# Router logits in the seam between two pairs: normed rows stationary, expert columns streamed

### What does this kernel compute?

```python
h = tok(x); h = concat([h, txt], axis=1)              # 64 x 228 x 256
h = h + attn(layernorm(h))                            # 16 heads, bias by distance, MLP 256-1024-256
xt = layernorm(h).reshape(N, 256)                     # N = 14592
scores = softmax(xt @ Wr, axis=-1)                    # the router: 256 x 8
G, idx = top_k(scores.T, N * 2 / 8)                   # 3648 tokens for each expert
out = h + scatter_add(G * expert_mlp(xt[idx]))
```

### What does the change do?

The router leaves attention. For pair `i - 2` it is done in the seam of iteration `i`. PE turns `xn2` (`pe_x2T`, eight transposes) into `SC[1]` behind `tok2`, and behind `pe_yT` it computes the logits (`pe_logits`): for each tile of 114 rows and each half of the 256 features, the turned rows `xsT` are stationary and the eight columns of `wr` are streamed, so that the result is 114 x 8 by tokens. The copy to `logitsT` and the last transposes are not there any more. ACT does its two copies to `xsT` ahead of those to `yT`. DVE copies the logits (`router_out`) behind `tail`. Four semaphores of their own (`x2_turned`, `x2_copied`, `router_made`, `router_copied`) take the place of the counts of bank `G[0]`; the scores of group 1 wait for `router_copied`. `logits` gets four tiles in front, and `xn2` is zeroed once, since the first seam has no pair `i - 2`.

With it, slots move: the third piece of `w2` from slot 3 to 4, two steps of block 0 of `next`, and block 1 of `next` from two steps each at slots 28, 29 and 30 to one each at 22, 24, 26, 27, 29 and 30. The first piece of `w2` waits for two blocks of `hT`, and the next three for two more each, where the first one waited for the last two.

```diff
@@ banks
-            "body": (body[0] + BANKED["turn"] + BANKED["router"] + [("next", 1)], body[1] + [("next", 0)]),
+            "body": (body[0] + BANKED["turn"] + [("next", 1)], body[1] + [("next", 0)]),
@@ pe_scores
+            if g == 1 and not first:
+                pe.wait_ge(router_copied, j)
@@ pe_w2
                 if n == 0:
-                    for m in range(MC - 2, MC):
+                    for m in range(2):
+                        part.wait_evacuated(pe, "w1", m)
+                if n in (1, 2, 3):
+                    for m in range(2 * n, 2 * n + 2):
                         part.wait_evacuated(pe, "w1", m)
@@ SLOTS
-        for n, slot in enumerate((0, 1, 3, 4, 5, 6, 7, 8, 9, 10)):
+        for n, slot in enumerate((0, 1, 4, 4, 5, 6, 7, 8, 9, 10)):
             SLOTS[slot].append(("w2", range(6 + n, 7 + n)))
-        for slot, work in ((17, ("yq", 0)), (20, ("yq", 1)), (21, ("x2T", 0)), (22, ("x2T", 1)), (23, ("rtT", 0)),
-                           (24, ("rtT", 1)), (26, ("rt", 0))):
+        for slot, work in ((17, ("yq", 0)), (20, ("yq", 1))):
             SLOTS[slot].append(work)
-        for m, steps in ((0, {11: 1, 12: 1, 13: 1, 16: 1, 18: 1, 19: 1}), (1, {28: 2, 29: 2, 30: 2})):
+        for m, steps in ((0, {11: 1, 12: 1, 13: 1, 15: 1, 16: 1, 18: 1}), (1, {22: 1, 24: 1, 26: 1, 27: 1, 29: 1, 30: 1})):
@@ the new functions on PE
+        def pe_x2T(j):
+            pe.wait_ge(xn2_done, j + 2)
+            for c in range(KC):
+                for t in range(NT):
+                    last = pe.transpose(SC[1][:, c, t * T:(t + 1) * T], xn2[:, t, c * 128:(c + 1) * 128], ident[0:T, 0:T])
+                last.then_inc(x2_turned, 1)
+
+        def pe_logits(j):
+
+            wait_standing(pe, x2_copied, KC * (j + 2))
             for t in range(NT):
+                for c in range(KC):
+                    last = pe.matmul(SC[1][0:T, 0, t * NE:(t + 1) * NE], xsT[:, c, t * T:(t + 1) * T], wr[:, c, :],
+                                     start=c == 0, stop=c == KC - 1)
+            last.then_inc(router_made, 1)
@@ PE, iteration
                 pe_tok2(part, i, 1)
+                pe_x2T(i - 2)
                 pe_yT(part, i - 1)
+                pe_logits(i - 2)
                 pe_wo(part, i - 1)
@@ ACT, exps
-                    if not first and g == 12:
-                        for c in range(KC):
-                            x2_transposed(part, c)
@@ ACT, iteration
+                x2_transposed(i - 2)
                 yT_evacuate(part)
@@ DVE, masked_probs
-                    if not first and g == 13:
-                        router_transposed(part)
-                    if not first and g == 14:
-                        router_out(part, j - 1)
@@ DVE, iteration
                 tail(part, i - 1)
+                router_out(i - 2)
                 front_b(part, i)
@@ POOL, start
+            pool.memset(xn2[:, :, :], 0.0)
```

More of the change, by code:

```diff
@@ L107, in sem @@
             return ctx.enter_context(nc.semaphore(name))
-        logits = sb("logits", [T, NTILES, NE])
+        logits_all = sb("logits", [T, NT + NTILES, NE])
+        logits = logits_all[:, NT:, :]
         ident = sb("ident", [128, 128])
@@ L261, in early_fusion_kernel @@
         ln2_stats, xn2_done = sem("ln2_stats"), sem("xn2_done")
+        x2_turned, x2_copied, router_made, router_copied = (
+            sem("x2_turned"), sem("x2_copied"), sem("router_made"), sem("router_copied"))
         h1_stored, xn2_stored = sem("h1_stored"), sem("xn2_stored")
@@ L306, in early_fusion_kernel @@
                       [("tok1", 1), ("tok2", 1)] + BANKED["front"][1] + BANKED["qkv"][1] + BANKED["qkT"] + [("next", 0)]),
-            "body": (body[0] + BANKED["turn"] + BANKED["router"] + [("next", 1)], body[1] + [("next", 0)]),
-            "final": (body[0] + BANKED["turn"] + BANKED["router"], body[1]),
-            "last": (BANKED["after"][0] + w1_blocks(0, 0, MC) + [("w2", 0), ("w2", 1)] + BANKED["router"],
+            "body": (body[0] + BANKED["turn"] + [("next", 1)], body[1] + [("next", 0)]),
+            "final": (body[0] + BANKED["turn"], body[1]),
+            "last": (BANKED["after"][0] + w1_blocks(0, 0, MC) + [("w2", 0), ("w2", 1)],
                      BANKED["after"][1] + w1_blocks(1, 0, MC)),
@@ L531, in pe_slot @@
                     pe_turn(part, j, work[1])
[L532 to L540, removed]
+                elif work[0] == "w2" and part.kind != "first":
+                    pe_w2(part, work[1])
         def pe_attention(part, j):
@@ L585, in pe_y2T @@
                 pe_transposes(part, ("y2T", c), lambda t: y2[:, t, c * 128:(c + 1) * 128])
[L587 to L606, removed]
+        def pe_x2T(j):
[6 more added lines that the diff above has]
+            wait_standing(pe, x2_copied, KC * (j + 2))
             for t in range(NT):
-                last = pe.transpose(part.g("rt", 0)[0:T, t * NE:(t + 1) * NE], logitsT[:, t * T:(t + 1) * T],
-                                    ident[0:NE, 0:NE])
-            pe_block(part, ("rt", 0), last)
+                for c in range(KC):
+                    last = pe.matmul(SC[1][0:T, 0, t * NE:(t + 1) * NE], xsT[:, c, t * T:(t + 1) * T], wr[:, c, :],
+                                     start=c == 0, stop=c == KC - 1)
+            last.then_inc(router_made, 1)
         RING = [G[0], G[1], SC[0][:, 0, :], SC[0][:, 1, :], SC[1][:, 0, :], SC[1][:, 1, :], Y[1]]
@@ L839, in _ @@
             pe_w2(part, range(16))
-            for c in range(KC):
[L841 to L844, removed]
+            pe.wait_ge(router_copied, PAIRS)
+            pe_x2T(PAIRS - 1)
+            pe_logits(PAIRS - 1)
             pe.wait_ge(score_ready, 2)
@@ L1070, in yT_evacuate, with x2_transposed @@
                     act_evacuate(part, ("yT", c), yT[:, c, :])
-            def x2_transposed(part, c):
-                act_evacuate(part, ("x2T", c), xsT[:, c, :])
+            def x2_transposed(j):
+                for c in range(KC):
+                    wait_standing(act, x2_turned, KC * (j + 1) + (c + 1))
+                    act.copy(xsT[:, c, :], SC[1][:, c, 0:W]).then_inc(x2_copied, 1)
             act.wait_ge(consts_in, 16 * (6 + NE + KC))
@@ L1108, in _ @@
             relu(part, range(4))
-            for c in range(KC):
-                x2_transposed(part, c)
+            x2_transposed(PAIRS - 1)
             act.wait_ge(shifted, 1)
@@ L1369, in mlp_stats, with router_out @@
                 stats(hy, mv2, ln2_stats)
[L1371 to L1377, removed]
-                dve.tensor_copy(dst, part.g("rt", 0)[0:T, 0:NT * NE].rearrange(
-                    "p (t e) -> p t e", e=NE)).then_inc(evacuated[part.bank("rt", 0)], 1)
+            def router_out(j):
+                wait_standing(dve, router_made, j + 2)
+                at = NT * (j + 1)
+                dst = logits_all[:, at:at + NT, :] if isinstance(j, int) else logits_all[:, bass.ds(at, NT), :]
+                dve.tensor_copy(dst, SC[1][0:T, 0, 0:NT * NE].rearrange("p (t e) -> p t e", e=NE)).then_inc(router_copied, 1)
             def tail(part, j):
@@ L1439, in _ @@
             mlp_stats(part)
-            router_transposed(part)
-            router_out(part, j)
-            part.wait_evacuated(dve, "rt", 0)
+            router_out(j)
+            dve.wait_ge(router_copied, PAIRS + 1)
             dve.wait_ge(h1_stored, 16 * (PAIRS + 1))
```

7 lines of the change are left out of this document (4 added, 3 removed).

### What does the profiler show before the change?

The page is one execution under the profiler, slowest core; times in us unless marked ns, Lnnn a source line. Parts: engine busy times, 40 slices in busy tenths (PEclk is TensorE's granted clock), DMA queues, the critical chain, the costliest instruction groups (busy, mean ns, idle before and its releaser), DMA issues. The chain is left out here.

```text
span 4520.5 us, 76799 instructions
## 1 busy us (share of the span) xinstructions
PE 3966.2 (88%) x26370; PEld 2347.5 (52%) x26370; DVE 2400.7 (53%) x4843; ACT 2034.7 (45%) x3373; POOL 1716.0 (38%) x1366
## 2 busy tenths in 40 slices
PE   2699999999899899999989989726999999999998
PEld 1455555555555555555555555414555555555554
DVE  3455555555555555555545555366555555555554
ACT  0344444444444444444434444223555655565654
POOL 1132223323222232332223232103766666666666
PEclk8799999999999999999999999857999999999999
DMA  7422212222221222222122120071333233333233
GB/s 114 76 38 37 47 32 41 42 36 38 35 47 34 40 43 33 38 35 47 34 40 47 30 43 15 17 190 42 56 51 64 46 63 64 47 63 63 46 46 46
DMA packets 302872, 222.26 MB, mean 49 GB/s; under 512 B 111524, under 2 KB 290182, under 8 KB 302710
## 3 DMA queue, kind: packets, MB, share of 16 engines
q1 hardware_dynamic: 183550, 157.86, 18.2%
q0 software_dynamic: 107264, 62.29, 8.9%
q10 hardware_dynamic: 11896, 0.05, 0.2%
HBM read 117.43 MB, written 63.57 MB: 40 GB/s over the span
## 5 line engine op out<-in xcount | busy, mean ns | idle before, releaser
L1395 DVE TENSOR_TENSOR pr<-pr,bias_t 114x684 f32<-114x684 f32 x512 | 439.0, 869 | 235.5 <-ACT pr L1027 231.0
L1574 DVE SCALAR_TENSOR_TENSOR hTs<-hTe,scales,hTs 128x456 f16<-128x456 f32 x514 | 322.6, 687 | 446.6 <-ACT hTs L1141 446.6
L505 PE MATMUL G<-w2m,hT 128*114 128x256 f32 x2048 | 521.9, 391 | 42.0 <-ACT hT L1066 22.2
L1744 POOL DMA_INDIRECT out_dram<-contrib,idx_cur x256 | 515.5, 2014 | 103.8 <-issue 77.4
L1027 ACT ACTIVATE pr<-SC 114x684 f32<-114x684 f32 x512 | 376.2, 742 | 368.5 <-PE SC L442 368.2
L900 PE MATMUL SC<-xgT,ws 128*128 128x456 f16 x2316 | 469.7, 358 | 0.0
L1737 POOL DMA_INDIRECT xg<-xn_rows,idx_cur x264 | 419.4, 1589 | 117.1 <-issue 60.0
L490 PE MATMUL G<-yT,w1m 128*128 128x456 f32 x1024 | 412.3, 551 | 10.5 <-ACT yT L973 10.5
L505 PEld LDWEIGHTS G<-w2m,hT 128*114 128x114 f32 x2048 | 338.0, 178 | 126.3 <-ACT hT L1066 43.4
L370 PE MATMUL G<-img,w1t 128*128 128x392 f32 x768 | 311.6, 523 | 51.0 <-DMA b2t<-in_L_tok_b_dram 50.1
L1675 POOL TENSOR_TENSOR rstd<-mv,ln_eps 114x4 f32<-114x4 f32 x32 | 7.0, 218 | 906.0 <-DVE mv L1264 906.0
(11 more groups left out here) (230 smaller groups left out, 6928.0 us busy)
## 6 DMA issues: line engine op xcount, KB each, us to landing
raw<-in_x_dram SPq DMA_DIRECT2D x192, 196.0 KB, 6.2
img<-turned SPq DMA_DIRECT2D x384, 98.0 KB, 2.8
we<-in_L_ffn_W_dram SPq DMA_DIRECT2D x34, 1024.0 KB, 7.6
out_dram<-hy SPq DMA_DIRECT2D x32, 456.0 KB
xn_rows<-xn SPq DMA_DIRECT2D x32, 456.0 KB
xg<-xn_rows,idx_cur POOLq DMA_INDIRECT x264, 3.8
out_dram<-contrib,idx_cur POOLq DMA_INDIRECT x256, 5.4
bias_by_distance<-pr SPq DMA_DIRECT2D x1, 3241.9 KB, 37.4
```

The source lines that it names most:

```text
L505: last = pe.matmul(part.g("w2", b)[0:T, at:at + D], hT[:, m, t * T:(t + 1) * T], w2m[:, m, :], start=m == 0, stop=m == MC - 1)
L1395: dve.tensor_tensor(pr[g % 4][:, :, :], pr[g % 4][:, :, :], bias_t[:, 2 * pair:2 * pair + 2, :], ALU.mult).then_inc(probs_done, 1)
L1574: dve.scalar_tensor_tensor(hTs[:, 1, m, :], hTe[:, m, :], scale_at(scales, 2, e), hTs[:, 0, m, :], ALU.mult, ALU.subtract).then_inc(h_spli ...
L1744: pool.indirect_dma_start(out=out_rows, out_offset=bass.IndirectOffsetOnAxis(ap=idx_cur[k4][:, t:t + 1], axis=0), in_=contrib[k][:, t, :], ...
```

### How long did it take before?

| | us |
|---|---|
| median of 3 runs | 4518.1 |
| the runs | 4512.38, 4518.1, 4521.21 |
| profiled execution | 4522.34 |
| its span, first to last instruction | 4520.5 |
| busy in the span: PE, DVE, ACT, POOL | 3966.2, 2400.7, 2034.7, 1716.0 |
| first `tok2` of pair 1 to first `tok2` of pair 31 (30 periods) | 2620.02 |

### What was expected?

PE bounds the kernel, with the router a knot in attention. A period was to be 87.33 - 4.9 - 1.9 - 0.8 + 0.7 = 80.4 us; 31 x 6.9 = 214 gave 4304, plus 6 for clock falls 4310 us, range 4280 to 4385.

### Did it help?

The edit saved 4.7% of the run time.

| | before | after |
|---|---|---|
| median of the runs, us | 4519.66 (4 runs) | 4299.74 (4 runs, 4297.36 to 4301.84) |
| ratio after / before | | 0.9526 [0.9507, 0.9544] |
| profiled execution, its span, us | 4522.34, 4520.5 | 4297.36, 4295.6 |
| 30 periods (`tok2` of pair 1 to `tok2` of pair 31), us | 2620.02 | 2417.17 |
| one period, us | 87.33 | 80.57 |

Read the clock first: the page's slices of the span of after, and the busy time by stretch (start:end length, busy and count of PE, PEld, DVE, ACT, POOL, then the granted clock). The slices alone do not tell: a 9 stands for 90% or more, and where the clock was 0.97 the slices of before show the same 9s. The stretches do.

What follows compares the result with a forecast made beforehand.

Steps and rivals of the forecast that it cites:

- tail of attention: From the scores before the router to `tok2`: 8.84 us for 13.77 once the router leaves, 4.9 us less a period.
- clock: In attention, without the router's 1.58 us idle, PE's clock holds: 1.9 us less a period.
- third piece of `w2`: Moved from slot 3 to 4, it saves 0.58 us idle and about 0.2 of changeover: 0.8 us a period.
- finer waits at the head of `w2`: They remove 0.72 us of waiting for `hT`, but `qkT` then waits for DVE's `qkp` anyhow: credited nothing.
- (a): In the seam, eight transposes of `xn2` behind `tok2` fill 0.84 us of PE idle: cost 0 to 0.16, taken 0.
- (c): Logits in the seam before `wo`: 16 loads 105 ns apart, 1.68 us; cost 0.7 us a period, 0 to 1.9.
- The upper end: Logits in the seam at 178 ns apart without overlap, costing 1.9 us: the run some 37 us later.
- the 6 us for a clock that falls in one seam in six: Allowance added to 4304 us for clock falls in about one seam in six, giving 4310 us.
- the main case: The whole run lands at 4280 to 4340 us; chance 0.63.
- Rival 1: Clock falls in the seam instead, 1.3 to 2.6 us a period in most seams: 4345 to 4385 us; chance 0.17.
- Rival 2: In attention, empty slots make PE stand before `pr` times `v`, about 2.8 us a period: 4395 us; chance 0.10.
- Rivals 3 and 4: Seam stays at 1.2 GHz through `qkv`, 4720 us, chance 0.05; wait for `xn2` only moves, about 4515, chance 0.03.

Runs made afterwards that it cites:

- run 7: Kernel before, router still in attention, but its steps and copies later and block 1 of `next` all at slot 31: 4455.38 us, ratio 0.9865.
- run 3: Kernel after with the third piece of `w2` back at slot 3 instead of 4: 4322.79 us, ratio 0.9588.
- run 9: Kernel after with the first piece of `w2` waiting again for the last two blocks of `hT`: 4302.02 us, ratio 0.9534.
- run 2: Kernel after with the 16 logit matmuls in the seam issued twice: 4407.92 us, ratio 0.9771.
- run 1: Kernel after with PE's wait for POOL's `xn2` put back at slot 21 of attention, no router work: 4322.04 us, ratio 0.9579.
- run 10: Kernel after with only POOL's copy `turned<-raw` moved ahead of `second_norm`, to the start of attention: 4302.74 us, ratio 0.9532.
- run 4: Kernel after with block 1 of `next` back at two steps each in slots 28, 29 and 30: 4433.48 us, ratio 0.9833.

### Why was the prediction right?

By its own terms, us a period:

| term | predicted | measured | from |
|---|---|---|---|
| tail of attention | -4.9 | -4.90 | timeline, 13.77 to 8.87 |
| clock | -1.9 | -1.88 |, 87.33 - 85.45, and no fall in after; 1.98 in run 7 |
| third piece of `w2` | -0.8 | -0.84 | run 3 |
| finer waits at the head of `w2` | 0 | +0.07 | run 9 |
| (a) transposes of `xn2` | 0 (0 to 0.16) | +0.17 | timeline, 1.01 for 0.84 |
| (c) logits | +0.7 (0 to 1.9) | +0.60 | timeline, 2.37 for 1.77 |
| sum | -6.9 | -6.78 | 87.33 - 80.57 = 6.76 |

The term for the clock is the same subtraction as in the prediction; after shows only that no fall is left to pay for. **The tail** came out as priced, and its one new wait too (0.59 for 0.54). **The transposes** cost 0.17 where I took 0. **The logits** stand 100 ns apart, the first two closer (1.53 us for 16), near the 105 I took, and `wo` did not wait for ACT. The weight loads of after by line (count, busy us, mean ns):

```profile
L597 PEld LDWEIGHTS SC<-wr,xsT 128*114 128x114 f32 x16 | 1.7, 180 | 0.0
```

Sixteen loads of 180 ns would need 2.88 us one after the other, and the logits run through in 1.53: the loads overlap each other and the matmuls. The sentence of the Trainium skill ("TensorE: Matmul & The Clock Gate", Part 3: Packing small matmuls) by which a load overlaps matmuls only with other row groups is not borne out for this shape. The same Part also lets a load into a background weight buffer run ahead; no run here shows whether that is what happened. The upper end, 37 us more, was not reached.

**What was off.** First, the 6 us for a clock that falls in one seam in six: no seam of after fell. The mechanism is there (run 2), its point is not reached. Run 2 adds narrow matmuls and no transposes, so no run here shows whether transposes count less for the clock, as the Trainium skill has it (same page, Part 4: PE-mode transpose); twice 1.0 us of them in a row did not bring it down. Second, the clock's cause: I put it on the idle of 1.58 us. Run 1 has 1.13 us of idle alone and falls in 3 of 30 periods, run 7 has the rest of the knot with an idle of 0.70 and holds; the 1.58 alone was not run, so the cause stays open. The size of the term did not depend on that. Third, the wait before `qkT` is 1.42, not 1.1: the 0.7 that `w2` starts earlier is all in it, as foreseen, and 0.3 more, of which 0.07 show in the period (run 9) and the rest was not traced. Fourth, some readings that do not enter the sum: the earlier trace rows cannot show a clock a little under its full level, since a 9 is 90% or more (the 0.97 is in the earlier trace rows); the pairs' stage ends at 2939.26 and so fills 26 of the 40 slices, not 29; and the upper end of (c), 4310 + 37, lies above the 4340 given for the main case.

**The last part.** Pair 31 was priced like any other, 6.9 us. From its `tok2` to the last logits it took 144.16 us before and 129.41 after, 14.7 less, so 8 more than priced. Before, its attention had a longer wait for `xn` and a longer stretch at low clock than the loop (timeline of PE and busy time by stretch, before):

```profile
2868.04 1.02 PE L359 MATMUL G<-ident,xn 114*128 114x114 f32 x4 [2.84 <-POOL xn L1678]
```

```profile
2861.68:2875.33 13.65, 9.30 (x72) 4.69 (x72) 5.12 (x9) 3.54 (x6) 6.20 (x5) 0.50 0.15 48
```

And the router of pair 31 itself, behind its wait for `xn` of 9.2 us before and 9.3 after, became 2.2 us shorter (2931.18 to the end of DVE's copy at 2939.26, 2715.92 to 2721.79), which I had not counted. Timeline of PE, before and after:

```profile
2931.18 1.02 PE L359 MATMUL G<-ident,xn 114*128 114x114 f32 x4 [9.21 <-POOL xn L1678]
```

```profile
2715.92 1.75 PE L589 MATMUL SC<-ident,xn 114*128 114x114 f32 x8 [9.32 <-POOL xn L1663]
```

The second stage was 7.5 us shorter in this profile. That is scatter, and some of pair 31 is too: from `tok2` of pair 31 to the end, after takes 1703.2 us and run 10, with the same code there, 1713.8; pair 31 alone takes 131.61 in run 10, with 13.65 us at low clock in its attention, where after has 3.41. Put together on the profiled execution, predicted 4308 + 6: -6 (seams), +4 (30 periods at 6.76 for 6.9), -8 (pair 31), -7.5 (second stage) gives 4297, and it was 4297.36. So the 30 periods, which the change is about, came out by their mechanism to 0.14 us each; that the total lies within 10 us owes something to chance, since what follows them differs by 10.6 us between after and run 10.

**The rivals.** Rival 1 is the first point above. Rival 2 said that PE would stand before `pr` times `v`. It named the wrong reason (empty slots) for a wait that is real in run 4: POOL's copy holds up a product, which the prediction did not see, and in after the cover is 0.4 us thick. That the steps of `next` were spread and so hid it is luck as far as the prediction goes. Rivals 3 and 4 did not show: no low clock behind the seam, no wait for `xn` in the loop.

### What carries over to other kernels?

Here a chain of short steps through three engines cost its round trips where PE was the bound. In such a case look for a place where PE already idles, and price the move by the timeline of that place, wait by wait; here that came out within 0.2 us a term. An edit that seems to help (spreading steps) may only cover something else: take away what it covers, here a copy on POOL, and the edit may be worth nothing. Where an undisturbed clock is part of the gain, double the work in the new place once, to see how far it is from falling there.

### What did the runs show of the hardware?

**A POOL copy holds up a DVE product of two inputs until it ends.** The product of `pr` with the bias takes 0.87 us, and 2.61 in after, where it starts 1.67 us after POOL's copy. It ends 0.73 us behind the copy, to the hundredth, in every period of after and in three kernels: after (2508.33 and 2507.60), run 4 (1528.22 + 4.27 = 1532.49 and 1528.28 + 3.48 = 1531.76) and run 10, where the pair of them has moved to the start of attention (1590.10 and 1589.37):

```profile
1586.52 2.85 POOL L1684 COPY turned<-raw 96x1568 f32<-96x1568 f32 x1 [6.53 <-PE SC L445]
...
1588.17 1.93 DVE L1382 TENSOR_TENSOR pr<-pr,bias_t 114x684 f32<-114x684 f32 x1 [1.80 <-ACT pr L1018]
```

The other way round, the copy takes 3.55 and 3.48 us where it starts just behind a product (after, run 4) and 2.85 where it starts alone. The Trainium skill ("SBUF — State Buffer", SBUF: two separate sides) says that an operation of DVE with two inputs in SBUF and one of GpSimd that reads SBUF share a pair of ports, which the first one keeps for its whole instruction. The trace agrees for the copy. It does not for POOL's `xn`, which reads SBUF too: the product at 2502.13 in after runs beside it and takes 0.87. No run here shows what makes the difference.

**The clock.** PE at 1.00 for 2508.71 us on end bore a wait of 1.42 us in every period, at `qkT` (after); a wait of 1.13 at slot 21 brought it down in 3 of 30 (run 1). So the length of one idle does not decide alone. Nor does the work near it: in run 1 all 30 periods have the same 1.13 with the same work around it, and before, all 30 have the same 1.58 and 0.63 in the knot, of which 28 fell. And in run 2 the clock fell behind 4.60 us in which PE was busy throughout. No run here shows what else decides.
